# Attention on one core: head parts in float32r, four heads to a tile, and the masks moved off TensorE

**Trace summary.** How to read it: one execution, slowest core, us unless ns; L and a number is a source line. 1 busy time by engine, 2 the same in 40 slices (tenths; PEclk the granted TensorE clock), 3 DMA queues, 4 the chain that set the end, 5 groups by cost and what they waited for, 6 DMA issues and landing times. The chain is left out here.

```text
span 1077.7 us, 18448 instructions
## 1 busy us (share of the span) xinstructions
PE 942.1 (87%) x6627; PEld 679.6 (63%) x6627; DVE 714.8 (66%) x1423; ACT 580.9 (54%) x959; POOL 383.7 (36%) x366
## 2 busy tenths in 40 slices
PE   3999898799953769999989999999699989959998
PEld 2667688699732445555555555554366668959985
DVE  5437686488496887787777887682243685738856
ACT  3444256477313447867666767747344433637742
POOL 2200377677312106161515341000130007767760
PEclk9999999799985789999999999999889989979999
DMA  7150222231320000000000000000113223222118
GB/s 208 40 176 5 87 75 55 68 100 39 109 72 1 1 1 1 2 1 2 3 3 2 2 2 2 2 2 2 50 40 114 71 42 99 55 61 87 59 40 237
DMA packets 79756, 54.40 MB, mean 50 GB/s; under 512 B 13360, under 2 KB 72368, under 8 KB 79408
## 3 DMA queue, kind: packets, MB, share of 16 engines
q1 hardware_dynamic: 73072, 41.25, 13.0%
q0 software_dynamic: 5120, 10.82, 3.4%
q10 hardware_dynamic: 1472, 1.12, 0.4%
HBM read 32.85 MB, written 20.19 MB: 49 GB/s over the span
## 5 line engine op out<-in xcount | busy, mean ns | idle before, releaser
L756 DVE TENSOR_TENSOR h<-ps,silu 128x512 f32<-128x512 f32 (+1 forms) x256 | 150.7, 589 | 202.5 <-ACT silu L486 199.3
L486 ACT ACTIVATE silu<-ps 128x512 f32<-128x512 f32 (+1 forms) x256 | 132.7, 518 | 279.7 <-PE ps L913 279.3
L1371 DVE TENSOR_REDUCE a_negm<-ps 128x1 bf16<-128x384 f32 (+3 forms) x352 | 217.8, 641 | 67.8 <-PE ps L1465 65.1
L1276 ACT ACTIVATE a_pm<-ps 128x1024 f32<-128x1024 f32 x160 | 164.1, 1028 | 78.1 <-PE ps L1486 76.4
L1463 PE MATMUL ps<-a_kt,a_qt 128*128 128x384 bf16 (+3 forms) x512 | 138.1, 312 | 18.0 <-DVE a_negm L1371 16.1
L1484 PE MATMUL ps<-a_qt,a_kt 128*128 128x384 bf16 (+3 forms) x512 | 116.7, 302 | 8.6 <-DMA a_qt<-a_nmt 4.7
L763 DVE TENSOR_TENSOR h_lo<-h,h_hi 128x320 fp32r<-128x320 f32 (+1 forms) x176 | 114.6, 651 | 0.0
L1463 PEld LDWEIGHTS ps<-a_kt,a_qt 128*128 128x128 bf16 x512 | 51.3, 101 | 95.3 <-DVE a_negm L1371 64.8
L913 PE MATMUL ps<-xgthi,whi 128*128 128x320 f32 x256 | 82.0, 320 | 23.9 <-POOL wlo L409 23.9
L1465 PE MATMUL ps<-mask_qk,ident_b 128*128 128x128 bf16 x512 | 100.6, 226 | 0.0
L1500 PE MATMUL ps<-a_pm,a_v 128*32 128x512 f32 (+3 forms) x1024 | 95.5, 444 | 1.1 <-ACT a_yt L1264 1.1
(11 more groups left out here) (236 smaller groups left out, 1949.2 us busy)
## 6 DMA issues: line engine op xcount, KB each, us to landing
routed_rows<-zero SPq DMA_DIRECT2D x16, 512.0 KB, 5.9
first<-routed_rows SPq DMA_DIRECT2D x20, 256.0 KB, 4.9
xn_rows<-xn SPq DMA_DIRECT2D x16, 256.0 KB, 2.4
wraw<-rg SPq DMA_DIRECT2D x16, 256.0 KB, 2.6
wraw<-ru SPq DMA_DIRECT2D x16, 256.0 KB, 3.0
wraw<-rd SPq DMA_DIRECT2D x16, 256.0 KB, 3.7
wraw<-routed_rows SPq DMA_DIRECT2D x12, 256.0 KB, 4.6
x<-x_in SPq DMA_DIRECT2D x4, 512.0 KB, 9.7
```

The costliest lines, as they stand in the source:

```text
L486: act.activation(s_[:, n % 2, 0:width(n)], ps[:, 2 * (n % 2), 0:width(n)], ACT.Silu).then_inc(S["silu_made"], 1)
L756: dve.tensor_tensor(h_[:, n % SPLITS, 0:w], ps[:, 2 * (n % 2) + 1, 0:w], s_[:, n % 2, 0:w], ALU.mult)\
L1276: act.activation(pm[j % 2][:, c, :], ps[:, bank:bank + 2, :].rearrange("p b c -> p (b c)"), ACT.Exp, scale=SC).then_inc(A["exp_made"], 1)
L1371: dve.tensor_reduce(negm[:, t, h:h + w], src, AX, ALU.max, negate=True).then_inc(A["m_reduced"], 1)
```

**Starting point.**

| what | number |
|---|---|
| median of 3 runs | 1077.73 us |
| profiled execution, its own time | 1079.55 us |
| span of the profile | 1077.7 us |
| busy over the span | PE 942.1, DVE 714.8, ACT 580.9, POOL 383.7 us |
| `exp` activations between 460 and 640 us | 71 of 160, 20 to a batch |
| L1189 POOL, power of 80 numbers a partition | 13151 ns each, 5 of them |
| L1184 POOL, product of 640 numbers a partition | 1254 ns each |
| L1256 ACT, keys of 1024 columns kept | 1007 ns each, 4 to a batch |
| L1234 ACT, one part of the queries stacked | 630 ns each, 6 to a batch |
| L913 PE, float32r matmul of 320 columns | 314 ns each; in the timeline they start 0.15 us apart |
| L1510 PE, four turns of 128x128 float32 | 0.66 us together |

**Task.**

```python
qkv = ternary_linear(x, w_qkv)              # 16 query heads, 4 key and 4 value heads, 8 wide
q, k = (rms_norm(q), rms_norm(k))
q = apply_rotary_emb(q, cos, sin)
k = apply_rotary_emb(k, cos, sin)
q = q * q_gain.astype(q.dtype)[None, None, :, None]
kr = jnp.repeat(k, rep, axis=2)             # rep = 4
vr = jnp.repeat(v, rep, axis=2)
scores = jnp.einsum('bqhd,bkhd->bhqk', q, kr) * scale
scores = jnp.where(causal[None, None], scores, jnp.asarray(-jnp.inf, scores.dtype))
probs = jax.nn.softmax(scores, axis=-1)
y = jnp.einsum('bhqk,bkhd->bqhd', probs, vr).reshape(bsz, seqlen, dim)
return ternary_linear(rms_norm(y), w_proj)
```

**Modification.** Queries and keys are kept as float32r parts (for queries high, high and low, for keys high, low and high) in 24 rows; with the row of the maxima at row 24 a head takes 32 rows, and four query heads, one of each key group, share one tile of 128 rows. The keys of a group stand in their own 32 rows and zeros in the others, so one matmul on the whole array gives one head. The masks of the scores go: GpSimd sets the exponentials above the diagonal to zero with `affine_select`. In the maxima, the query tiles 3 and 2 (512 and 384 keys, one head to a bank) get their mask on VectorE, by `tensor_tensor_reduce` with a tile of mask values; tiles 1 and 0 keep the mask matmul. The maxima come in two halves of eight heads, each with its own `place`. The float32 splitting on VectorE shrinks to one subtraction a batch. The rotation, the normalisation of x and the root's refinement go to GpSimd (from batch 1 on for the first two), the root itself to ScalarE as Ln and Exp. The loop over batches is written out, and the lead shrinks to 12 of 160 slots, with three buffers for queries, keys and values. Head order in the weights and the gain is changed to match.

```diff
-HS = 64
-NEG_ROW = 32
+RG = 32
+NEG_ROW = 24
...
+                qn = t_("qn", [P, TPB, NH, RG], F32R)
+                kn = t_("kn", [P, TPB, NKV, RG], F32R)
+                qt = [t_(f"qt{i}", [P, REP, SEQ], F32R) for i in range(3)]
+                kt = [t_(f"kt{i}", [P, NKV, SEQ], F32R) for i in range(3)]
+                v1 = [t_(f"v1{i}", [P, TPB, NKV, 32]) for i in range(3)]
+                negm = t_("negm", [P, 2, TPB, 2 * NKV], BF16)
+                nmt = t_("nmt", [2 * NKV, SEQ], F32R)
+                causal = t_("causal", [P, SEQ])
+                unread = t_("unread", [P, 2, SEQ], BF16)
...
+                MAX = [(q, h, 1) for q in (3, 2) for h in range(2 * NKV)] + [(1, h, 2) for h in range(0, 2 * NKV, 2)] +\
+                      [(0, h, 4) for h in range(0, 2 * NKV, 4)]
...
+                SLOTS = SETS * BATCH * NS
+                PERIOD = SETS * NS
+                PREPARE = {
+                    0: [("norm_x",)], 2: [("turn_x",)], 3: [("project", 0)], 4: [("project", 1)], 5: [("keep_v",), ("square",)],
+                    6: [("mean_square",)], 7: [("norm",)], 8: [("rotate", 0), ("rotate", 1)], 9: [("rotate", 2), ("rotate", 3)],
+                    10: [("rotate", 4)], 11: [("high_q", 0), ("high_q", 1), ("stack_k",)], 12: [("low_q",), ("turn_k",)],
+                    13: [("turn_q", 0)], 14: [("turn_q", 1)], 15: [("turn_q", 2)], 18: [("turn_q", 3)],
+                }
...
+                        for m in range(NM * (at + LEAD) // (2 * NS), NM * (at + LEAD + 1) // (2 * NS)):
+                            if m < NALL:
+                                jobs.append(("maximum", m))
...
+                        def place(h):
+
+                            b, half = divmod(h, HALVES)
+                            sp.wait_ge(A["m_kept"], h + 1)
+                            for g in range(NKV):
+                                row = RG * g + NEG_ROW
+                                sp.dma_start(qt[b % 3][row:row + 1, 2 * half:2 * half + 2, :].bitcast(F32),
+                                             nmt[2 * g:2 * g + 2, :].bitcast(F32)).then_inc(A["m_placed"], 16)
...
+                        def stack_k(b):
+
+                            pool.wait_ge(A["rotated"], b + 1)
+                            if b > 0:
+                                pool.wait_ge(A["k_turned"], b)
+                            mine.link(pool.tensor_copy(kn[:, :, :, 0:HD], rot[:, :, NH:HK, :]))
+                            pool.tensor_copy(kn[:, :, :, 2 * HD:3 * HD], rot[:, :, NH:HK, :])
+                            pool.tensor_tensor(kn[:, :, :, HD:2 * HD], rot[:, :, NH:HK, :], kn[:, :, :, 0:HD], ALU.subtract)\
+                                .then_inc(A["kn_made"], 1)
...
+                        def scores(q, c):
+
+                            pool.wait_ge(A["exp_made"], NS * q + c + 1)
+                            at = pm[q % 2][:, c, :]
+                            if c < 2:
+                                diag, pattern = at.rearrange("p (r q) -> p r q", r=2)[:, :, 0:P], [[0, 2], [1, P]]
+                            elif c == NS - 1:
+                                diag, pattern = at.rearrange("p (r q) -> p r q", r=NKV)[:, :, 0:P], [[0, NKV], [1, P]]
+                            else:
+                                diag, pattern = at.rearrange("p (r k q) -> p r k q", r=2, q=P)[:, :, 0:2, :], [[0, 2], [0, 2], [1, P]]
+                            pool.affine_select(out=diag, in_=diag, pattern=pattern, base=0, channel_multiplier=-1,
+                                               compare_op=ALU.is_ge, fill=0.0).then_inc(A["masked"], 1)
...
+                            act.copy(qn[:, :, :, n * HD:(n + 1) * HD], rot[:, :, 0:NH, :]).then_inc(A["q_high"], 1)
...
+                            for g in range(NKV):
+                                last = act.copy(kt[b % 3][grp(g), g, :], ps[grp(g), BM, :])
...
+                        def low_q(b):
+
+                            dve.wait_ge(A["q_high"], 2 * b + 1)
+                            dve.tensor_tensor(qn[:, :, :, 2 * HD:3 * HD], rot[:, :, 0:NH, :], qn[:, :, :, 0:HD], ALU.subtract)\
+                               .then_inc(A["q_low"], 1)
...
+                        def maximum(m):
+                            half, (t, h, w) = m // NM % HALVES, MAX[m % NM]
+                            keys = P * (t + 1)
+                            if m == 0:
+                                dve.wait_ge(A["set_up"], 1)
+                            dve.wait_ge(A["m_made"], m + 1)
+                            if w > 1:
+                                last = dve.tensor_reduce(negm[:, half, t, h:h + w],
+                                                     ps[:, BX + m % 2, 0:w * keys].rearrange("p (h k) -> p h k", k=keys), AX, ALU.max, negate=True)
                             else:
+                                last = dve.tensor_tensor_reduce(
+                                    out=unread[:, m % 2, 0:keys], in0=ps[:, BX + m % 2, 0:keys], in1=causal[:, SEQ - keys:SEQ],
+                                    scale=-1.0, scalar=-MASKED, op0=ALU.add, op1=ALU.min, accum_out=negm[:, half, t, h:h + 1])
+                            last.then_inc(A["m_reduced"], 1)
...
+                            bank = ps[:, BX + m % 2, :]
+                            for n in range(w):
+                                g, i = divmod(h + n, 2)
+                                mm = pe.matmul(bank[:, n * keys:(n + 1) * keys], qt[b % 3][:, 2 * half + i, t * P:(t + 1) * P],
+                                               kt[b % 3][:, g, 0:keys], start=True, stop=w == 1)
+                                if w > 1:
+                                    mm = pe.matmul(bank[:, (n + 1) * keys - P:(n + 1) * keys], ident_b[:], mask_qk[:], start=False, stop=True)
+                            mm.then_inc(A["m_made"], 1)
...
+                        def scores(q, c):
+                            n, (b, i) = NS * q + c, divmod(q, SETS)
+                            if c == 0 and i % 2 == 0:
+                                pe.wait_ge(A["m_placed"], 16 * NKV * (q // 2 + 1))
                             if n >= 2:
                                 pe.wait_ge(A["exp_made"], n - 1)
-                            bank = 2 * ((NS * j + c) % 2)
+                            bank = 2 * (n % 2)
                             for r, k, o in SCORES[c]:
-                                out_ = ps[:, bank + o // 512, o % 512:o % 512 + SEQ - k * P]
-                                pe.matmul(out_, kt[p][:, 2 * j + r % 2, k * P:(k + 1) * P], qt[p][:, 2 * j + r // 2, k * P:SEQ],
-                                          start=True, stop=False)
-                                mm = pe.matmul(out_[:, 0:P], ident_b[:], mask_kq[:], start=False, stop=True)
+                                mm = pe.matmul(ps[:, bank + o // 512, o % 512:o % 512 + SEQ - k * P], kt[b % 3][:, r, k * P:(k + 1) * P],
+                                               qt[b % 3][:, i, k * P:SEQ], start=True, stop=True)
                             mm.then_inc(A["s_made"], 1)
...
+                        def values(q, i):
+
+                            (b, _), k = divmod(q, SETS), KEY_ORDER[i]
+                            pe.wait_ge(A["masked"], NS * q + KEY_MASKS[i])
                             if i == 0:
-                                pe.wait_ge(A["exp_made"], NS * (g + 1))
...
```

More of the change, by code:

```diff
@@ L1025, in attention @@
                 xat = t_("xat", [P, SEQ])
-                qkv = [t_(f"qkv{i}", [P, TPB, QKV]) for i in range(2)]
+                qkv = t_("qkv", [P, TPB, QKV])
                 sq = t_("sq", [P, TPB * HK, HD])
@@ L1068, in attention @@
                 NS = len(SCORES)
-                WHERE = {(r, k): (c, o) for c, lot in enumerate(SCORES) for r, k, o in lot}
-                KEY_ORDER = (0, 1, 3, 2)
-                def order():
[L1077 to L1111, removed]
-                    return jobs
@@ L1114, in attention @@
[L1114 to L1135, removed]
@@ L1136, in attention @@
-                ORDER = order()
[L1138 to L1153, removed]
-                        turn(i, i % 2)
+                KEPT = {(r, k): (c, o) for c, lot in enumerate(SCORES) for r, k, o in lot}
@@ new lines, in order @@
+                def order():
+                    jobs = [(job[0], 0, *job[1:]) for u in sorted(PREPARE) for job in PREPARE[u] if job not in (("keep_v",), ("turn_q", 2), ("turn_q", 3))]
+                    for at in range(-LEAD, SLOTS + PERIOD):
+                        q, c = divmod(at, NS)
+                        if at == -LEAD + 1:
+                            jobs += [("keep_v", 0), ("turn_q", 0, 2), ("turn_q", 0, 3)]
+                        if (at + 2) % (2 * NS) == 0 and 0 <= (at + 2) // (2 * NS) < HALVES * BATCH:
+                            jobs.append(("place", (at + 2) // (2 * NS)))
+                        if 0 <= at < SLOTS:
+                            jobs.append(("scores", q, c))
```

(134 more changed lines are left out.)

354 lines of the change are left out of this document (125 added, 229 removed), and 2 rows, old and new, of the table SCORES.

**Outcome.** New time over old: 1.0127, so slower.

The kernel after takes 1091.64 us (median of 4 runs, 1089.49 to 1091.91) against 1077.39 us before on the same chip: ratio 1.0127, 95% interval 1.011 to 1.0145. It is slower by about 14 us, where 1026 us was forecast. In the other rounds of measuring, the kernel before had medians of 1078.14 to 1078.95 us, so a difference between runs of different rounds is uncertain by about 2 us.

A forecast was written before the change was run, and what follows sets the result against it. TensorE's work plus bank waits was taken to set the pace: batches falling from 50.7 to about 45 us save 44 us, the shorter lead some 8, so 1077.7 - 52 = 1026 us, range 985 to 1068 us.

The forecast's parts named there:

- The bound: Steady attention: TensorE, fullest at 56.2 of 60 us, sets the pace by its work, about 42 us a batch, plus bank waits.
- The length of a batch: Steady attention, 400 to 700 us, before the change: 71 exponentials in 180 us, 20 to a batch, make 50.7 us.
- the bf16 rate, so the products should cost no more: Scores and maxima on TensorE: float32r of 320 columns starts 0.15 us apart, so no added cost; TensorE at 37 us a batch.
- the same share of waiting as now: Steady batches: with waiting as at 42 of 50.7 us, a batch takes about 45 us, saving 5.5 x 8 = 44 us.
- Off the path: GpSimd's 20 mask operations and rotation, an estimated 28 us a batch, cost nothing since values trail by five slots.
- ScalarE's work: ScalarE in a steady batch: its work drops from about 38 to 33 us.
- The masks of the maxima on VectorE: Maxima of 512 columns: the 690 ns reduction becomes a tensor_tensor_reduce taken at 690 to 750 ns.
- the strongest way to be wrong: tensor_tensor_reduce on PSUM costs 1.1 us, VectorE fills at 46, batch about 53 us, kernel about 1090 us; slower 0.12.
- The lead: Before the first exponentials, where TensorE idles a third of the time: the shorter lead gives some 8 us more.

**Why the prediction was wrong.**

The main cause of the measured outcome is the weight load of float32r: it turns a gain into a loss. With the turned queries and keys stored as bf16 alone, the changed kernel took 1065.5 us, 13 us under the kernel before; with float32r it took 1091.6 us. But that is 26 of the 65.6 us between forecast and result. The other 39.5 us are for the most part waiting of TensorE in the new order of jobs, which even in bf16 leaves a batch longer (50.4 us) than before the change (48.9 us).

- The bound was read rightly. TensorE's own work is most of a batch, 42.5 of 48.9 us by the starts of its matmuls (42 was forecast), and the engines' in-order lists add waits. The length of a batch was read from one stretch of slower batches, 50.7 us, where seven batches take 48.5 us each.
- The step that failed is that float32r products come at "the bf16 rate, so the products should cost no more", which gave 37 us of work a batch. Measured were 40.7 us, and 36.6 us with bf16. The rate was taken from matmuls of 320 columns that start 0.15 us apart. A float32r load lasts 193 ns and a bf16 load 99 ns, and float32r loads in a row start 0.11 us apart at best (two of them take 0.30 us together), bf16 loads beside matmuls of 128 columns 0.056 us. Behind 320 columns that is hidden; behind 128 columns, which in bf16 start 0.056 us apart, it isn't. Four scores of 128, 384, 128 and 384 columns took 0.84 us and in bf16 0.60 us; a product of 128 columns with its mask came every 0.19 us and in bf16 every 0.12 us. The prediction said that no row shows 128 columns, and then put no cost on it but a wider range.
- The Trainium skill has this in "TensorE: Matmul & The Clock Gate", section "Weight-path perf modes — Fast Weight Load (FWL) and DoubleRow": the fast load is on when the number of weights is 128 and the type is not FP32. The trace agrees, if float32r counts as FP32: 193 ns against 99 ns a load.
- A second step failed: that waiting keeps "the same share of waiting as now". That gave about 8 us of waiting a batch; it was 11.8 us, and 13.7 us in bf16. Work taken off TensorE came back in part as waiting: the kernel before, without the mask matmuls of its scores, lost 4.8 us of work and only 2.4 us of length a batch. And the new order has waits of its own. Adding the output one slot later gave 8.6 us; doing without the two table loads a batch that stand ahead of the roots gave 8.2 us.
- "Off the path" was said of GpSimd. It holds for the masks of the exponentials: no wait of the values for them stands in the trace of the kernel after. It doesn't hold for the rotation, whose result TensorE waits for before it turns the keys, 1.0 us a batch, and more in bf16. But putting the rotation back on VectorE made the kernel 21 us slower: VectorE then stands in its list for the roots and the maxima with it, TensorE stood 2.98 us, and its matmuls then ran at half clock for about 7 us.
- ScalarE's work was forecast at 33 us a batch. It came to about 34 us (195.2 of 300 us busy), though the forecast didn't name the two table loads of 1283 ns each that Ln and Exp bring. The fall "from about 38" was misread: it was about 35 us before (216.4 of 300 us). The Trainium skill, "ScalarE: Activation LUTs", section "What ACT_TABLE_LOAD costs", gives about 1283 ns for the load itself, and the trace agrees. The page adds about 1380 ns of draining to every switch, and the trace shows none: a load starts at 570.22 us, 0.03 us after an exponential of the scores ends, and its activation at 571.51 us.
- The masks of the maxima on VectorE were right: 688 ns for 512 columns where 690 to 750 was forecast, so what the prediction named as the strongest way to be wrong, 1.1 us each, did not come about. With them put back on TensorE the kernel took 1100.5 us, 9 us more.
- The lead was undervalued: the time from the end of the first expert layer to the first exponential fell by 26 us, not 8. Some of it is given back in the last batch, 37.7 us and not 27.0.

What stays open is how the rest of the growth in waiting divides. No single wait holds it: two edits took about 8 us each and were not tried together. Moving all maxima and the preparation with them two slots earlier cost 32 us, and there matmuls at half clock are an estimated 2.5 of the 5.4 us that a batch is longer.

**What to carry to other kernels.**

The cost of a matmul in a new type has to be read at the narrowest width in use, from the row of its weight load as well as its own: here a load of 193 ns was hidden behind 320 columns and not behind 128. When engines run in-order lists over shared banks, part of the work taken off the fullest engine may come back as waiting (half of it in the kernel before), so a forecast that keeps the share of waiting can be too good. Before a job is moved to another engine, ask what else stands behind it in that engine's list while it waits for its input. And look at the granted clock of a slower run before its length is put down to the order of its jobs.

**What the runs showed of the hardware.**

Two things were not expected. Ln and Exp in turn load a table each time, 1283 ns twice a batch, though exponentials of the scores stand on both sides; the profile of 460 to 640 us after has them as

```profile
L1257 ACT ACT_TABLE_LOAD x4 | 5.1, 1283 | 0.1
L1259 ACT ACT_TABLE_LOAD x4 | 5.1, 1283 | 0.1
```

And a long stand of TensorE can be paid a second time. With the rotation on VectorE, TensorE did 1.24 us of matmuls in 4 us and stood for 2.98 us, and then ran at a granted clock of 0.50 and 0.60 in the next 3 and 4 us before it came back to 1.00. With the maxima and the preparation two slots earlier, a stand of 3.8 us was followed by 10 us at a mean of 0.55, and in bf16 a stand of 2.1 us by 4 us at 0.57. In the kernel after, where the longest of these stands was 1.3 us, the clock stayed at 1.00 from 400 to 700 us.
